# Turning a quarter of the attention probabilities on VectorE, in squares that pass through a scratch in memory

### What does this kernel compute?

```python
def attention(x, ctx, Wq, Wk, Wv, Wo, bo):      # 16 heads of 64
    q = (x @ Wq).reshape(B, N, H, DH).transpose(0, 2, 1, 3)
    k = (ctx @ Wk).reshape(B, M, H, DH).transpose(0, 2, 1, 3)
    v = (ctx @ Wv).reshape(B, M, H, DH).transpose(0, 2, 1, 3)
    sim = jnp.einsum('bhid,bhjd->bhij', q, k) * SCALE
    attn = jax.nn.softmax(sim, axis=-1)
    out = jnp.einsum('bhij,bhjd->bhid', attn, v)
    return out.transpose(0, 2, 1, 3).reshape(B, N, I) @ Wo + bo

x = attention(layer_norm(x, ln1_g, ln1_b), layer_norm(x, ln1_g, ln1_b), Wq1, Wk1, Wv1, Wo1, bo1) + x
x = attention(layer_norm(x, ln2_g, ln2_b), context, Wq2, Wk2, Wv2, Wo2, bo2) + x
hg = layer_norm(x, ln3_g, ln3_b) @ Wff1 + bff1
h, gate = (hg[..., :FF], hg[..., FF:])
x = h * jax.nn.gelu(gate, approximate=False) @ Wff2 + bff2 + x
```

### What does the change do?

Of each batch's four units the first is no longer turned by TensorE. VectorE turns it in squares of 32 x 32 (its step is the same, S + 3), which leaves every square on the 32 partitions that it came from. One transfer writes the squares to a scratch in DRAM (128 partitions x 512 elements for 128 keys), and when that has landed and the values of the batch before are weighed, four transfers (three for 77 keys) bring them back with the square of keys j on partitions 32j and up. The weighing reads this unit from `pt_sq`, the other three from `pt`, now a ring of three. ScalarE no longer copies that unit's turned probabilities; it takes over the copy of the first half of `ot_ps` from VectorE. One item of self attention moves two steps later. The loads that SyncE issues keep their conditions and are put in the order of the steps, between the new transfers.

```diff
 CHUNKS = INNER // P
 HG = 4
 UPB = HEADS // HG
+BY_SQUARES = 1
+BY_PE = UPB - BY_SQUARES
 LAYERS = 2
 B = 64 // NCORES
 D_CTX, J_CTX = 96, 77
 EPS = 1e-5
 PS_BANK = 512
-VRING, PRING, TRING = 2, 4, 5
+VRING, PRING = 2, 4
+SQUARE, SQUARES = 32, 4
 IBANKS = 3
 WARM_UP = 20
 
...
                 a = 0
-                for s, count in enumerate((0, 0, 3, 1, 0, 2, 2, 0)):
+                for s, count in enumerate((0, 0, 3, 1, 0, 1, 2, 1)):
                     for _ in range(count):
                         self.put(base + (g - 1) * U + s, ("w", L, 0, g, a))
                         a += 1
...
         rrec = sb("rrec", [P, PRING, HG])
-        pt = sb("pt", [P, TRING, HG * P])
+        pt = sb("pt", [P, BY_PE, HG * P])
+        sq = sb("sq", [P, SQUARES, BY_SQUARES * HG, SQUARE])
+        pt_sq = sb("pt_sq", [P, SQUARES, BY_SQUARES * HG, SQUARE])
         ot = sb("ot", [P, 2, CHUNKS // 2, P])
...
 
+        def turned_by_pe(k):
+
+            return k // UPB * BY_PE + max(0, k % UPB + 1 - BY_SQUARES)
+
+        def wait_probs_free(engine, k):
+
+            if k % UPB < BY_SQUARES:
+                engine.wait_ge(squares_turned, k // UPB * BY_SQUARES + k % UPB + 1)
+            else:
+                engine.wait_ge(turned, turned_by_pe(k))
+
+        def moved_by(ab):
+
+            return 16 * sum(PHASES[bb // B % 2].squares for bb in range(ab + 1))
+
         def ff_y_ps(b):
 
...
             return residual_no(L, n, b) - B + 1
+
+        def copy_weighed(engine, copy, ab, half):
+
+            engine.wait_ge(pv, 2 * ab + HALF_NO[half] + 1)
+            if ab:
+                engine.wait_ge(y_half, 2 * (ab - 1) + half + 1)
+            copy(ot[:, half, :, :], ot_ps[half][:].rearrange("p (c n) -> p c n", n=P)).then_inc(ot_s[half], 1)
+        HALF_NO = (0, 1)
...
-                    splits_done(("f1", L, 0, 1))
-                    load_raw(L + 1, 0, 0)
-                    load_raw(L + 1, 0, 1)
+            def move_squares(L, n, b):
+
+                ab = att_batch(L, n, b)
+                sp.wait_ge(squares_turned, (ab + 1) * BY_SQUARES)
+                squares = PHASES[n].squares
+                if ab:
+                    sp.wait_ge(moved, moved_by(ab - 1))
+                sp.dma_start(turns[:, 0:squares], sq[:, 0:squares].rearrange("p j h c -> p j (h c)")).then_inc(stored, 16)
+                sp.wait_ge(stored, 16 * (ab + 1))
+                if ab:
+                    sp.wait_ge(pv, 2 * ab)
+                for j in range(squares):
+                    rows = min(SQUARE, (PHASES[n].J - j * SQUARE + 15) // 16 * 16)
+                    sp.dma_start(pt_sq[j * SQUARE:j * SQUARE + rows].rearrange("c i h x -> c i (h x)"),
+                                 turns[:, j].rearrange("(i c) x -> c i x", i=SQUARES)[0:rows]).then_inc(moved, 16)
+
...
+                        splits_done(("f1", L, 0, 1))
+                        load_raw(L + 1, 0, 0)
+                        load_raw(L + 1, 0, 1)
+                unit = unit_at(S - T_LAG)
+                if unit and unit[3] == BY_SQUARES - 1:
+                    move_squares(*unit[:3])
             STORES = (FG, B - 2, B)
             start = 0
...
                 for half in range(2):
+                    if half == 0:
+                        pe.wait_ge(moved, moved_by(ab))
                     for h in range(half * HEADS // 2, (half + 1) * HEADS // 2):
-                        u, t, col = k - UPB + 1 + h // HG, h % HG, h % (HEADS // 2) // 2 * P
+                        u, t, col = h // HG, h % HG, h % (HEADS // 2) // 2 * P
+                        turned_h = pt_sq[0:J, :, h, :] if u < BY_SQUARES else pt[0:J, u - BY_SQUARES, t * P:(t + 1) * P]
                         ins = nc.tensor.matmul(ot_ps[half][DH * (h % 2):DH * (h % 2) + DH, col:col + P],
-                                               v_sb[0:J, ab % VRING, h * DH:(h + 1) * DH],
-                                               pt[0:J, u % TRING, t * P:(t + 1) * P], start=True, stop=True)
+                                               v_sb[0:J, ab % VRING, h * DH:(h + 1) * DH], turned_h, start=True, stop=True)
                     ins.then_inc(pv, 1)
 
             def project(L, n, b, q, k):
                 ab = att_batch(L, n, b)
                 if b == 0:
                     pe.wait_ge(wo_in, 16 * (2 * L + n + 1))
+                pe.wait_ge(ot_s[0], ab + 1)
                 for half in range(2):
-                    pe.wait_ge(ot_s, 2 * ab + half + 1)
+                    if half:
+                        pe.wait_ge(ot_s[1], ab + 1)
                     for ch in range(CHUNKS // 2):
                         c = half * CHUNKS // 2 + ch
...
                 unit = unit_at(S - T_LAG)
-                if unit:
+                if unit and unit[3] >= BY_SQUARES:
                     turn_probs(*unit)
                 unit = unit_at(S - PV_LAG)
...
                 J = PHASES[n].J
-                act.wait_ge(turned, k + 1)
-                if k >= TRING:
-
-                    act.wait_ge(pv, (k - TRING) // 2 + 1)
-                nc.scalar.copy(pt[0:J, k % TRING, :], tr_ps[0:J, :]).then_inc(pt_s, 1)
+                act.wait_ge(turned, turned_by_pe(k))
+                if k >= UPB:
+
+                    act.wait_ge(pv, 2 * att_batch(L, n, b))
+                nc.scalar.copy(pt[0:J, q - BY_SQUARES, :], tr_ps[0:J, :]).then_inc(pt_s, 1)
 
             for S in STEPS:
...
                 unit = unit_at(S - T_LAG)
-                if unit:
+                if unit and unit[3] >= BY_SQUARES:
                     copy_turned(*unit)
-                for it in plan.late.get(S - 1, []) + plan.rest.get(S, []):
+                unit = unit_at(S - PV_LAG)
+                late = plan.late.get(S - 1, []) + plan.rest.get(S, [])
+                if unit and unit[3] == UPB - 1:
+                    copy_weighed(act, nc.scalar.copy, att_batch(*unit[:3]), 0)
+                for it in late:
                     item_hi(it)
 
...
 
+            def turn_squares(L, n, b, q, k):
+
+                ab, squares = att_batch(L, n, b), PHASES[n].squares
+                dve.wait_ge(probs_normed, k + 1)
+                if q == 0 and ab:
+                    dve.wait_ge(stored, 16 * ab)
+                nc.vector.transpose(sq[:, 0:squares, HG * q:HG * (q + 1), :].rearrange("p j t c -> p t j c"),
+                                    probs[:, k % PRING, :, 0:squares * SQUARE].rearrange("p t (j c) -> p t j c", c=SQUARE)
+                                    ).then_inc(squares_turned, 1)
+
             def norm_rows(X):
                 start, G = plan.groups[X][2:]
...
+                if unit and unit[3] < BY_SQUARES:
+                    turn_squares(*unit)
                 unit = unit_at(S - PV_LAG)
                 if unit and unit[3] == UPB - 1:
-                    ab = att_batch(*unit[:3])
-                    for half in range(2):
-                        dve.wait_ge(pv, 2 * ab + half + 1)
-                        if ab:
-                            dve.wait_ge(y_half, 2 * (ab - 1) + half + 1)
-                        nc.vector.tensor_copy(ot[:, half, :, :], ot_ps[half][:].rearrange("p (c n) -> p c n", n=P)).then_inc(ot_s, 1)
+                    copy_weighed(dve, nc.vector.tensor_copy, att_batch(*unit[:3]), 1)
                 unit = unit_at(S - Y_LAG)
                 last_rows = unit and unit[3] == UPB - 1
...
     nc = bacc.Bacc("TRN2", target_bir_lowering=False, num_devices=NCORES)
     aps = {k: nc.dram_tensor("in_" + k, v.shape, mybir.dt.from_np(v.dtype), kind="ExternalInput").ap() for k, v in maps[0].items()}
+    turns = nc.dram_tensor("turns", (P, SQUARES, BY_SQUARES * HG * SQUARE), F32, kind="Internal").ap()
     y = nc.dram_tensor("out_y", maps[0]["x"].shape, F32, kind="ExternalOutput").ap()
     block_kernel(nc, aps["x"], aps["ctx"], (aps["wqk1"], aps["wqk2"]), (aps["wv1"], aps["wv2"]), aps["wo"], aps["bo"],
-                 aps["par"], aps["w1"], aps["w2"], y)
+                 aps["par"], aps["w1"], aps["w2"], turns, y)
     r = run(nc, [{"in_" + k: v for k, v in m.items()} for m in maps], core_ids=list(range(NCORES)))
```

More of the change, by code:

```diff
@@ L60, in __init__ @@
         self.w_items = HEADS // heads_per_item
+        self.squares = -(-keys // SQUARE)
 SELF = Attention(0, 2, P, P, 2)
@@ L213, in residual_no, with block_kernel @@
     return (L * 3 + n) * B + b
-def block_kernel(nc, x_in, ctx_in, wqk, wv, wo, bo, par, w1, w2, out):
+def block_kernel(nc, x_in, ctx_in, wqk, wv, wo, bo, par, w1, w2, turns, out):
     plan = Plan()
@@ L319, in block_kernel @@
         scores, nmax_s, exps, recips, probs_normed = sem("scores"), sem("nmax_s"), sem("exps"), sem("recips"), sem("probs_normed")
-        turned, pt_s = sem("turned"), sem("pt_s")
-        pv, ot_s, y_half = sem("pv"), sem("ot_s"), sem("y_half")
+        turned, pt_s, squares_turned, stored, moved = sem("turned"), sem("pt_s"), sem("squares_turned"), sem("stored"), sem("moved")
+        pv, y_half = sem("pv"), sem("y_half")
+        ot_s = [sem(f"ot_s{i}") for i in range(2)]
```

(42 more changed lines are left out.)

### Where does the old version spend its time?

One profiled execution on the slowest core, in us unless ns is written; L12 is line 12 of the kernel. 1 busy time (PEld: TensorE's weight loads), 2 busy tenths in 40 slices (PEclk: granted clock), 3 DMA queues, 4 the chain that ended last, 5 costly groups with the idle time before them and its releaser, 6 DMA issues.

```text
span 450.5 us, 10660 instructions; the slowest of 8 cores (449.2 to 450.5 us)
## 1 busy us (share of the span) xinstructions
PE 438.4 (97%) x3702; PEld 392.4 (87%) x3702; DVE 320.3 (71%) x780; ACT 332.3 (74%) x1343; POOL 171.4 (38%) x220
## 2 busy tenths in 40 slices
PE   8999999999999999999999999999999999999997
PEld 8878898888998997888988889898899899888897
DVE  3979687687767666765779776768876776676564
ACT  2787888778888877875368978787888788676722
POOL 2445643432324553431222545333423334434320
PEclk9999999999999999999999999999999999999999
DMA  7910000003001002000022000000100000000001
GB/s 202 265 37 0 2 2 1 0 3 95 1 10 39 2 2 95 1 1 2 1 83 82 1 2 1 1 1 2 49 1 2 1 2 2 0 2 1 1 1 48
DMA packets 4661, 11.81 MB, mean 26 GB/s; under 512 B 1344, under 2 KB 1856, under 8 KB 4608
## 3 DMA queue, kind: packets, MB, share of 16 engines
q1 hardware_dynamic: 4608, 11.13, 8.2%
HBM read 10.61 MB, written 0.52 MB: 25 GB/s over the span
## 4 chain that ended last, share of the span: by engine, by line
PE 86%; DVE 5%; ACT 5%; issue 2%; POOL 1%; ACTq 0%; POOLq 0%; DVEq 0%
PE ot_ps L657 13%; PE ot_ps L670 12%; PE tr_ps L640 11%; PE it_ps L505 9%; PE it_ps L507 8%; PE it_ps L506 8%; PE sc_ps L505 7%; PE sc_ps L506 5%; PE sc_ps L507 5%; ACT probs L774 3%; PE tr_ps L685 2%; PE ot_ps L685 2%; PE it_ps L525 1%; PE it_ps L563 1%; DVE xn L891 1%
## 5 line engine op out<-in xcount | busy, mean ns | idle before, releaser
L492 POOL TENSOR_TENSOR probs<-probs,rrec 128x308 f32<-128x308 f32 (+1 forms) x128 | 111.7, 873 | 213.2 <-DVE rrec L926 213.0
L774 ACT ACTIVATE probs<-sc_ps,nmax 128x128 f32<-128x128 f32 (+1 forms) x512 | 171.4, 357 | 6.4 <-DVE nmax L902 6.1
L774 ACT ACTIVATION_READ_ACCUMULATOR probs<-sc_ps,nmax 128x1 f32 x512 | 110.3, 215 | 0.0
L785 ACT COPY pt<-tr_ps 77x512 f32<-77x512 f32 (+1 forms) x128 | 75.7, 591 | 40.8 <-PE tr_ps L640 40.4
L821 DVE TENSOR_TENSOR w_lo<-it_ps,w_hi 128x312 fp32r<-128x312 f32 (+1 forms) x128 | 73.5, 584 | 28.8 <-ACT w_hi L748 27.4
L748 ACT CAST w_hi<-it_ps 128x312 fp32r<-128x312 f32 (+1 forms) x128 | 64.2, 506 | 30.8 <-PE it_ps L507 27.8
L902 DVE TENSOR_REDUCE nmax<-sc_ps 128x4 f32<-128x308 f32 (+1 forms) x128 | 73.5, 575 | 7.3 <-PE sc_ps L507 6.0
L640 PE MATMUL tr_ps<-ident,probs 128*128 128x128 f32 (+1 forms) x512 | 77.3, 273 | 0.2
L640 PEld LDWEIGHTS tr_ps<-ident,probs 128*128 128x128 f32 (+1 forms) x512 | 62.8, 143 | 8.5 <-issue 1.0
L657 PE MATMUL ot_ps<-pt,v_sb 128*64 128x128 f32 (+1 forms) x1024 | 63.0, 276 | 0.0
L670 PE MATMUL ot_ps<-wo_sb,ot 128*128 128x128 f32 x512 | 62.4, 275 | 0.0
(11 more groups left out here) (96 smaller groups left out, 699.3 us busy)
## 6 DMA issues: line engine op xcount, KB each, us to landing
raw<-in_wqk SPq DMA_DIRECT2D x4, 512.0 KB, 5.4
wo_sb<-in_wo SPq DMA_DIRECT2D x4, 512.0 KB, 7.4
raw<-in_wqk SPq DMA_DIRECT2D x4, 448.0 KB, 7.8
hid<-in_wv SPq DMA_DIRECT2D x2, 512.0 KB, 6.7
raw<-in_w SPq DMA_DIRECT2D x2, 512.0 KB, 4.0
hid<-in_wv SPq DMA_DIRECT2D x2, 384.0 KB, 6.8
f_sb<-in_w SPq DMA_DIRECT2D x1, 512.0 KB, 12.3
bo_bc<-in_bo SPq DMA_DIRECT2D x1, 384.0 KB, 10.2
```

Source lines behind the costliest of these rows:

```text
L492: nc.gpsimd.tensor_tensor(pr, pr, rrec[:, k % PRING, :].unsqueeze(2).to_broadcast([P, HG, J]), ALU.mult).then_inc(probs_normed, 1)
L774: ins = nc.scalar.activation(probs[:, k % PRING, t, 0:ph.J], sc_ps[k % 2][:, t * ph.JP:t * ph.JP + ph.J], ACT.Exp, bias=nmax[:, k % PRING, ...
L785: nc.scalar.copy(pt[0:J, k % TRING, :], tr_ps[0:J, :]).then_inc(pt_s, 1)
```

### What were the times without the change?

| | |
|---|---|
| time, median of 3 | 452.55 us (452.33 to 452.59) |
| the profiled execution | 452.26 us |
| its span, slowest core (core 6) | 450.5 us |
| span of the other cores | 449.2 to 450.2 us |
| TensorE clock granted | 1.00 on all cores |
| engines busy | PE 438.4, DVE 320.3, ACT 332.3, POOL 171.4 us |
| DMA traffic | 11.81 MB in 4661 packets |

### What happened to the run time?

The edit saved 3.0% of the run time.

The changed kernel takes 439.04 us (438.6 to 439.26, 4 runs) against 452.57 us for the kernel before, run beside it: ratio 0.970, 95% interval 0.9684 to 0.9717, so 13.5 us or 3.0% less. The profiled execution's spans are 435.1 to 437.4 us, the clock 0.999 to 1.000 on all cores.

The account below looks back on a forecast made before the run. The prediction took TensorE's stream of matmuls to bound the kernel: 452.5 - 16.5 (transposes removed) + 2.5 (late exponentials and item halves) + 0.5 (shared queue) = 439 us, 80% between 434 and 448.

Parts of the forecast that it names:

- What bounds the kernel: TensorE, busy 438.4 of 450.5 us, sets the time; every microsecond taken from its stream comes back if no new wait opens.
- The size of the stream: TensorE's four turning matmuls per batch, gone in 32 batches, were to save 14.1 to 18.9 us, taken as 16.5.
- the lower bound of 14.1 us: Low end of TensorE's predicted saving: 32 batches at 0.44 us, what four turning matmuls hold in a common step.
- New waits and the other engines: With shorter steps, exponentials and items' halves come late now and then, charged 2.5 us; other engines roughly swap work.
- The exchange of copies: ScalarE loses 32 copies and takes 32 of VectorE's, 0.685 us each; VectorE turns squares instead, about 0.7 us each.
- The round trip: Squares' way out to DRAM and back: about 2 us out and 3 to 5 us back were to fit.
- a budget of 11 us: Time for the trip: about 13 us (430 us by 32 batches) until the squares are read, less the 1.90 us weighing.
- Its price for a return: Transfers bringing squares back from DRAM: 3 to 5 us, with a 512 KB load landing in 4.0 us as reference.
- the shared queue: Weight loads sharing the queue with the new transfers come a few times only and were charged 0.5 us.
- The way to slower: Late returns make TensorE wait each batch: 5 us gives near 596 us, 1 us gives 468; chance of slower 0.11.
- The rival: Four returns served one after another at 4.0 us, 16 against 11 us, ending near 596 us; chance of slower 0.11.

### Why was the prediction right, and where its terms were off?

**What bounds the kernel.** The prediction, 439 us, rested on this: TensorE sets the time, and what leaves its stream of matmuls comes back. This was right, and it is the main cause of the 13.5 us by which the kernel got faster. With TensorE's transposes of each batch's first unit put back as extra work, and VectorE's squares, the transfers and the shared copies all kept, the kernel took 452.02 us against 451.98 before. Between one weighing of the values and the next, those four transposes cost 0.42 to 0.58 us in 29 of 31 intervals, mostly 0.44, which is what they hold TensorE in the chain of waits.

**The size of the stream.** The prediction put the transposes taken away at 16.5 us, midway between 32 x 0.44 and 32 x 0.59 us, because the one weighing step that it had read showed 0.59 us. This term was too large. That step stood behind a group of head products, which happens once a layer; in twelve of the thirteen weighing steps of the kernel before between 40 and 200 us the four transposes hold 0.44 us (ten) or 0.50 us (two). The kernels with and without them differ by 13.4 us, or 0.42 us a batch, and even the lower bound of 14.1 us is a little high: it counts all 32 batches, and the turnings ahead of the first weighing and at the start of the second layer gave nearly nothing.

**New waits and the other engines.** The prediction charged 2.5 us for exponentials and item halves that come late. Beside the kernel with the extra transposes, the one without transfers has TensorE idle 12.4 us instead of 11.5, 0.9 us more. The exchange of copies mattered little: with both copies back on VectorE, 17 us more busy there, the kernel took 439.29 us. So this term was too large as well, and that the sum met the measured 439.04 us so closely is luck: 16.5 - 3.0 and 14.1 - 0.6 both make 13.5.

**The round trip.** The prediction allowed 2 us for the store and 3 to 5 us for the returns in a budget of 11 us. In the batch looked at, the store landed in 2.2 us and the last return 3.4 us after the first was issued, 5.6 us in all, and the squares were read 5.1 us later: this was right. Its price for a return came from one row of 512 KB loads at 4.0 us, while the other rows of 512 KB loads on the same page stood at 5.4 to 12.3 us, so the choice of row was fortunate. It charged 0.5 us for the shared queue. Without the transfers the kernel took 437.92 us, a ratio of 0.9687 against 0.9700 (0.6 us, which the confidence intervals do not separate from nothing), and the traces put 0.5 us ahead of the first weighing and nothing behind it; on the slowest core that is one wait of 1.1 us, for a return that landed 4.8 us after its issue. The size held, but not the cause named for it, weight loads on the same queue: the last load ahead of that trip was issued at 15.44 us and the store at 28.83. Why that return was slow stays open. The budget had a flaw: 13 us a batch is the span divided by 32, with both feed-forward stages in it. Batches of cross attention follow each other every 9 us (weighings at 158.29 and 167.27 us), with three returns instead of four. There the squares usually land some 2 us before they are read, and in two batches on the slowest core, whose store took 2.9 and 3.2 us, 0.3 and 0.1 us before. The margin is far smaller than predicted.

**The way to slower.** The rival was four returns served one after another at 4.0 us each. That did not come about: they are issued 0.43 us apart and overlap. But the mechanism behind it, a trip that no longer fits, is real and near. With two of four units turned by squares the kernel took 483.87 us: TensorE waited 33.3 us in 19 batches and lost up to 24 us more to a clock that was granted at 0.50 behind one such wait, at a mean of 0.950. The same kernel without transfers took 429.54 us.

### What carries over to other kernels?

Where one engine is busy 97% of the span, price its work by how long it holds the engine in the chain of waits (0.44 us for four transposes), and read several steps: 273 ns, the mean duration of one transpose in the profile, and one odd step both say too much. A detour through DRAM on idle queues is nearly free while its trip (5.6 us here) ends before the reader comes. Hold it against the shortest interval between readers (8.9 us here, not 13) and against its slowest transfers, not against averages. The price beyond that point is steep: each wait is paid on the bounding engine, and in this kernel again in its clock.

### What did the runs show of the hardware?

- VectorE's 32 x 32 transpose of 128 x 512 fp32 took 0.68 us, as much as a copy of that size from PSUM (0.68 us); of 128 x 384 it took 0.55 us.
- Returns of 64 KB in pieces of 512 bytes landed in 2.2 us in the median, and four overlapped; a store of 256 KB in 2.2 us. Single ones took up to 4.8 and 3.8 us. Where twice the bytes moved, the medians were 2.9 and 2.6 us, and single transfers took up to 4.7 and 5.0 us.
- The kernel's DMA traffic rose from 11.81 to 25.98 MB and its packets from 4661 to 24374 for about 0.6 us. After the first weighing no interval between weighings differed by more than 0.02 us from the kernel without transfers.
- After a wait of 4.4 us TensorE went on at 0.50 of its clock, and 32 matmuls took 3.68 us that take 1.90 us at full clock. With a mean clock of 0.950 the clock lost up to 24 us beside waits of 33.3 us.
- With two units by squares and no transfers, a stretch in which TensorE was busy 2.42 of 4 us was followed by one at 0.67 on one core; another core, busy 2.41 of the same 4 us, stayed at 1.00.
